# Gated cross-attention block with int8 FFN: order of weight clips and bias additions, split of the second layer norm's statistics, and sharing of the first up tiles

## The diff under test

In the output stage GpSimd clips both weight pieces of a quarter before it adds the output bias to the chunks that follow, and the additions are spread as chunk 2, chunk 3, chunks 4 and 5, chunks 6 and 7 behind the four quarters. ScalarE takes the statistics of chunks 0 and 1, 2 and 3, 4, 5 and 6 behind the four quarters, and chunk 7 at the end, with its three tiles one by one. In chunks 6 and 7 ScalarE takes the statistics of three tiles and VectorE those of one. The standard deviations are taken in two parts, of chunks 0 to 5 and of chunks 6 and 7. In the up stage the first six tiles (before: eight) are rounded on VectorE, and ScalarE scales all six (before: four of eight, GpSimd the other four); tiles 6 and 7 take the path of the later tiles: scale, clip and round on GpSimd, take-off on ScalarE.

```diff
--- before.py
+++ after.py
@@ -993,14 +993,17 @@
             pool.wait_ge(self.w_rounded, 2 * b + s + 1)
             nc.gpsimd.tensor_scalar(self.w[:, s], self.w[:, s], MAGIC + 127.0, MAGIC - 127.0, ALU.min, ALU.max).then_inc(self.w_clipped, 1)
 
+        def bias_x(n):
+
+            pool.wait_ge(self.x_loaded[n % 2], 16 * (n // 2))
+            add_output_bias(nc, k, n % 2).then_inc(self.xb_ready, 1)
+
         pool.sem_inc(self.xb_ready, 2)
-        for b in range(B - 1):
+        for b, chunks in enumerate(((2,), (3,), (4, 5), (6, 7))):
             for s in range(2):
                 clip_w(b, s)
-                pool.wait_ge(self.x_loaded[s], 16 * (b + 1))
-                add_output_bias(nc, k, s).then_inc(self.xb_ready, 1)
-        for s in range(2):
-            clip_w(B - 1, s)
+            for n in chunks:
+                bias_x(n)
 
     def tensor(self, nc, pe, k, banks, free):
         pe.sem_inc(self.projected, 8)
@@ -1023,7 +1026,7 @@
         out = k.w_int[:].rearrange("p i (b n) -> p i b n", b=B)
         nc.scalar.activation(self.spare[:], k.eps[:], ACT.Sqrt)
         act.wait_ge(self.w_inv_ready, 1)
-        for b in range(B):
+        for b, chunks in enumerate(((0, 1), (2, 3), (4,), (5, 6))):
             for s in range(2):
                 act.wait_ge(self.w_loaded[s], 16 * (b + 1))
                 nc.scalar.activation(self.w[:, s], self.w[:, s], ACT.Identity, scale=self.w_inv[:, s:s + 1], bias=k.magic[:, 0:1]).then_inc(self.w_rounded, 1)
@@ -1033,30 +1036,51 @@
                 if b + 1 < B:
                     act.wait_ge(self.w_done, 2 * b + s + 1)
                     self.load_w(act, d, b + 1, s)
-            for s in range(2):
-                self.first_statistics(nc, act, k, 2 * b + s)
-        var = lambda t: self.mv[:].rearrange("p (n t) m -> p n t m", t=4)[:, :, t:t + 2, 1]
-        std = lambda t: self.std[:].rearrange("p (n t) -> p n t", t=4)[:, :, t:t + 2]
-        act.wait_ge(self.squared, TOK // P // 2)
-        nc.scalar.activation(std(0), var(0), ACT.Sqrt, scale=1.0 / D, bias=k.eps[:, 0:1]).then_inc(self.std_ready, 1)
-        act.wait_ge(self.aggr_done, TOK // P // 2)
-        nc.scalar.activation(std(2), var(2), ACT.Sqrt, bias=k.eps[:, 0:1]).then_inc(self.std_ready, 1)
+            for n in chunks:
+                self.first_statistics(nc, act, k, n)
+        var = self.mv[:].rearrange("p (n t) m -> p n t m", t=4)
+        std = self.std[:].rearrange("p (n t) -> p n t", t=4)
+
+        def deviation(first, last):
+
+            many = self.summed_tiles(first)
+            act.wait_ge(self.squared, self.tiles_before(last))
+            nc.scalar.activation(std[:, first:last, 0:many], var[:, first:last, 0:many, 1], ACT.Sqrt, scale=1.0 / D, bias=k.eps[:, 0:1]).then_inc(self.std_ready, 1)
+            act.wait_ge(self.aggr_done, 4 * last - self.tiles_before(last))
+            nc.scalar.activation(std[:, first:last, many:4], var[:, first:last, many:4, 1], ACT.Sqrt, bias=k.eps[:, 0:1]).then_inc(self.std_ready, 1)
+
+        deviation(0, self.LATE)
+        self.first_statistics(nc, act, k, 2 * B - 1)
+        deviation(self.LATE, 2 * B)
         nc.scalar.activation(self.spare[:], k.eps[:], ACT.Gelu)
 
+    LATE = 2 * B - 2
+
+    def summed_tiles(self, n):
+        return 3 if n >= self.LATE else 2
+
+    def tiles_before(self, n):
+        return sum(self.summed_tiles(i) for i in range(n))
+
     def first_statistics(self, nc, act, k, n):
 
 
-        for t in range(2):
-            act.wait_ge(self.x2_ready, 4 * (n + 2) + t + 1)
-            act.wait_ge(self.squared, 2 * n)
-            nc.scalar.activation(self.through[:, t], k.x2[:, 4 * n + t], ACT.Copy, accum_out=self.sums[:, 4 * n + t:4 * n + t + 1]).then_inc(self.summed, 1)
-        for t in range(2):
-            act.wait_ge(self.summed, 2 * n + t + 1)
-            nc.scalar.activation(self.mv[:, 4 * n + t, 0:1], self.sums[:, 4 * n + t:4 * n + t + 1], ACT.Copy, scale=1.0 / D).then_inc(self.mean_ready, 1)
-        for t in range(2):
-            act.wait_ge(self.mean_ready, 2 * n + t + 1)
-            nc.scalar.activation(self.through[:, t], k.x2[:, 4 * n + t], ACT.Square, scale=-1.0, bias=self.mv[:, 4 * n + t, 0:1],
-                                 accum_out=self.mv[:, 4 * n + t, 1:2]).then_inc(self.squared, 1)
+        done = self.tiles_before(n)
+        groups = [(0, 1), (2,)] if n >= self.LATE else [(0, 1)]
+        if n == 2 * B - 1:
+            groups = [(0,), (1,), (2,)]
+        for tiles in groups:
+            for t in tiles:
+                act.wait_ge(self.x2_ready, 4 * (n + 2) + t + 1)
+                act.wait_ge(self.squared, done + tiles[0])
+                nc.scalar.activation(self.through[:, t % 2], k.x2[:, 4 * n + t], ACT.Copy, accum_out=self.sums[:, 4 * n + t:4 * n + t + 1]).then_inc(self.summed, 1)
+            for t in tiles:
+                act.wait_ge(self.summed, done + t + 1)
+                nc.scalar.activation(self.mv[:, 4 * n + t, 0:1], self.sums[:, 4 * n + t:4 * n + t + 1], ACT.Copy, scale=1.0 / D).then_inc(self.mean_ready, 1)
+            for t in tiles:
+                act.wait_ge(self.mean_ready, done + t + 1)
+                nc.scalar.activation(self.through[:, t % 2], k.x2[:, 4 * n + t], ACT.Square, scale=-1.0, bias=self.mv[:, 4 * n + t, 0:1],
+                                     accum_out=self.mv[:, 4 * n + t, 1:2]).then_inc(self.squared, 1)
 
     def weight_scales(self, nc, dve, k):
         dve.wait_ge(self.w_all_ready, 1)
@@ -1069,6 +1093,7 @@
 
         for n in range(2 * B):
             s = n % 2
+            own = self.summed_tiles(n)
             dve.wait_ge(self.xb_ready, n + 1)
 
             def residual(t):
@@ -1078,8 +1103,8 @@
 
             def statistics(t):
                 dve.wait_ge(self.x2_ready, 4 * (n + 2) + t + 1)
-                if t == 2 and n > 0:
-                    dve.wait_ge(self.aggr_done, 2 * n)
+                if t == own and n > 0:
+                    dve.wait_ge(self.aggr_done, 4 * n - self.tiles_before(n))
                 nc.vector.bn_stats(stats[:, t], k.x2[:, 4 * n + t]).then_inc(self.stats_done, 1)
 
             def extrema(t, many):
@@ -1089,27 +1114,27 @@
                                             negate=(m == 1)).then_inc(self.x2_topped, 1)
 
             def aggregate():
-                dve.wait_ge(self.stats_done, 2 * (n + 1))
-                for t in range(2, 4):
+                dve.wait_ge(self.stats_done, 4 * (n + 1) - self.tiles_before(n + 1))
+                for t in range(own, 4):
                     nc.vector.bn_aggr(mv[:, 4 * n + t], stats[:, t]).then_inc(self.aggr_done, 1)
 
             if n < 2 * B - 1:
                 for t in range(4):
                     residual(t)
-                for t in range(2, 4):
+                for t in range(own, 4):
                     statistics(t)
                 extrema(0, 4)
                 aggregate()
             else:
                 for t in range(4):
                     residual(t)
-                    if t >= 2:
+                    if t >= own:
                         statistics(t)
                     if t == 3:
                         aggregate()
                     extrema(t, 1)
 
-        dve.wait_ge(self.std_ready, 2)
+        dve.wait_ge(self.std_ready, 4)
         nc.vector.reciprocal(k.rstd2[:], std[:]).then_inc(self.end_step, 1)
         dve.wait_ge(self.end_step, 1)
         nc.vector.scalar_tensor_tensor(out=k.shift2[:], in0=mv[:, :, 0], scalar=-1.0, in1=k.rstd2[:], op0=ALU.mult, op1=ALU.mult).then_inc(self.end_step, 1)
@@ -1139,16 +1164,16 @@
         par = Params(nc, ctx, "x")
         RING = 4
         ring = [ctx.enter_context(nc.psum_tensor(f"hid{i}", [P, 2, HALF], F32)) for i in range(RING)]
-        odd_scaled = sem("first_odd_tiles_scaled")
         first_scaled, first_rounded, first_quantized = sem("first_tiles_scaled"), sem("first_tiles_rounded"), sem("first_tiles_quantized")
         coef_ready, scaled, clipped = sem("scale_shift_ready"), sem("x_scaled"), sem("x_clipped")
-        rounded, quantized = sem("x_rounded"), sem("x_quantized")
+        limits_ready, rounded, quantized = sem("x_limits_ready"), sem("x_rounded"), sem("x_quantized")
         xq_turned, copied = sem("xq_turned"), sem("xq_copied")
         multiplied, gelu_done, top_step = sem("hidden_multiplied"), sem("gelu_done"), sem("extrema_done")
         stored = [sem(f"gelu_stored{i}") for i in range(NG)]
         block = ctx.enter_context(nc.Block())
 
         SPLIT = 4
+        EARLY = 6
         FLOW = [("T", i) for i in range(PER // 2)]
         for u in range(SPLIT):
             FLOW += [("A", u), ("T", PER // 2 + u)]
@@ -1180,31 +1205,30 @@
                 nc.gpsimd.tensor_tensor(x2, x2, k.b2[:].rearrange("p (o e) -> p o e", o=1).to_broadcast([P, 4, D]), ALU.add)
 
             def scale(i):
-                if i - NX < PER:
+                if 0 <= i - NX < EARLY:
                     pool.wait_ge(first_quantized, i - NX + 1)
-                else:
```

(39 more changed lines are left out.)

## The computation

```python
# x: (4, 1024, 512); ctx: (4, 1024, 512); 16 heads; W1: (2048, 512), W2: (512, 2048)
x = x + tanh(g_xattn) * attention(layernorm(x), ctx, mask)   # with Wq, Wk, Wv, Wo and biases
h = layernorm(x)                       # over the 512 features, eps 1e-5
h = gelu(qlinear(h, W1, b1))
x = x + tanh(g_ffn) * qlinear(h, W2, b2)

def qlinear(x, W, b):
    sx = max((max(x) - min(x)) / 255, 1e-8)            # over the whole tensor
    zx = clip(round(-min(x) / sx) - 128, -128, 127)
    xq = clip(round(x / sx) + zx, -128, 127)
    sw = max(max(abs(W)) / 127, 1e-8)
    wq = clip(round(W / sw), -127, 127)
    return einsum("bsh,oh->bso", xq - zx, wq) * (sx * sw) + b
```

## Where the time went without the edit

| | before |
|---|---|
| time, median of 3 runs | 1517.72 us (1515.02 to 1518.13) |
| span of the profiled execution | 1512.8 us |
| TensorE busy | 1399.2 us (92%) |
| VectorE busy | 1262.4 us (83%) |
| ScalarE busy | 898.5 us (59%) |
| GpSimd busy | 906.9 us (60%) |
| output stage, first matmul to coefficients of the up stage | 1121.3 to 1217.4 us |
| up stage, coefficients to the last extrema | 1217.4 to 1374.3 us |

### Its profile

How to read it: one execution, slowest core, us unless ns; L and a number is a source line. 1 busy time by engine, 2 the same in 40 slices (tenths; PEclk the granted TensorE clock), 3 DMA queues, 4 the chain that set the end, 5 groups by cost and what they waited for, 6 DMA issues and landing times. The chain is left out here.

```text
span 1512.8 us, 34312 instructions
## 1 busy us (share of the span) xinstructions
PE 1399.2 (92%) x14598; PEld 578.3 (38%) x14598; DVE 1262.4 (83%) x1313; ACT 898.5 (59%) x1050; POOL 906.9 (60%) x697
## 2 busy tenths in 40 slices
PE   5999999779999999999999999999989869974997
PEld 2444444323333333333333343333334334431443
DVE  5877777588898989898989898989738889998886
ACT  4333233147777777767777767777764878763453
POOL 6421111068888888888888888888865579900100
PEclk9999999999999999999999999999999979996999
DMA  9665565761253123312331233120028526545885
GB/s 306 203 217 185 173 204 170 188 168 41 57 144 86 45 60 89 85 51 54 89 86 49 55 89 85 43 62 19 16 89 292 197 111 269 232 167 195 291 307 208
DMA packets 126925, 207.11 MB, mean 137 GB/s; under 512 B 11956, under 2 KB 65204, under 8 KB 125248
## 3 DMA queue, kind: packets, MB, share of 16 engines
q1 hardware_dynamic: 117504, 186.68, 39.9%
q10 hardware_dynamic: 5856, 9.44, 1.9%
q0 software_dynamic: 3424, 8.95, 1.8%
HBM read 124.29 MB, written 72.35 MB: 130 GB/s over the span
## 5 line engine op out<-in xcount | busy, mean ns | idle before, releaser
L763 POOL TENSOR_TENSOR x<-x 128x512 f32<-128x512 f32 x512 | 662.3, 1308 | 137.3 <-ACT x L817 133.3
L852 DVE TENSOR_REDUCE row_max<-ring 128x1 f32<-128x1024 f32 x512 | 610.2, 1215 | 79.8 <-PE ring L662 76.7
L817 ACT ACTIVATE x<-ring 128x1024 f32<-128x1024 f32 x512 | 513.9, 1024 | 227.6 <-PE ring L724 226.0
L686 PE MATMUL o_acc<-x,v 128*32 128x512 f32 x2048 | 264.6, 592 | 3.2 <-ACT x L817 2.3
L724 PE MATMUL ring<-ffn_w_int 128*32 128x512 f16 x2560 | 194.7, 380 | 2.5 <-DVE row_max L852 0.3
L662 PE MATMUL ring<-ffn_w_int 128*32 128x512 f16 x2560 | 193.8, 379 | 0.5
L695 PE MATMUL sum_acc<-x,ones 128*32 128x512 f32 x1024 | 132.2, 592 | 1.4 <-POOL x L763 1.4
L662 PE MATMUL ring<-x 128*32 128x512 f16 x1536 | 118.9, 390 | 12.6 <-DVE row_max L852 8.4
L1474 PE MATMUL down<-ffn_w_int,hq 128*128 128x512 bf16 x512 | 115.1, 386 | 16.0 <-ACT hq L1460 16.0
L1262 PE MATMUL hid<-xqT,ffn_w_int 128*128 128x512 bf16 x512 | 118.5, 386 | 9.4 <-ACT xqT L1292 8.3
L724 PEld LDWEIGHTS ring<-ffn_w_int 128*32 128x32 f16 x2560 | 63.0, 96 | 152.7 <-DVE row_max L852 78.1
(11 more groups left out here) (208 smaller groups left out, 2058.6 us busy)
## 6 DMA issues: line engine op xcount, KB each, us to landing
scratch_G<-gelu SPq DMA_DIRECT2D x56, 512.0 KB, 2.6
g_in<-scratch_G SPq DMA_DIRECT2D x28, 1024.0 KB, 5.9
x<-in_ctxT SPq DMA_DIRECT2D x8, 1024.0 KB, 7.2
x<-in_x SPq DMA_DIRECT2D x8, 1024.0 KB, 8.9
v<-scratch_V SPq DMA_DIRECT2D x16, 512.0 KB, 7.8
scratch_V<-x SPq DMA_DIRECT2D x28, 256.0 KB, 3.1
out<-x POOLq DMA_DIRECT2D x7, 1024.0 KB, 7.5
ffn_w_int<-scratch_QH SPq DMA_DIRECT2D x20, 256.0 KB, 4.1
```

The lines of the kernel that those rows point to most:

```text
L686: last = nc.tensor.matmul(oacc[h * DK:(h + 1) * DK], v[buf][:, kt, h * DK:(h + 1) * DK], prob[:, s % 2, h, part], tile_position=(0, h * DK ...
L763: nc.gpsimd.tensor_tensor(pair[:, s % 2, h], prob[:, s % 2, h, 0], prob[:, s % 2, h, 1], ALU.add).then_inc(pair_done, 1)
L817: nc.scalar.activation(prob[:, s % 2, h], ring[slot][:], ACT.Exp, scale=SM_SCALE).then_inc(exp_done, 1)
L852: nc.vector.tensor_reduce(mraw[:, i:i + 1], ring[slot][:], AX.XY, ALU.max).then_inc(max_done, 1)
```

## A guess before measuring

VectorE was taken to set the end, in the output stage and behind the up stage's twelfth gelu; 4.0 us gain less 0.8 us loss gives 3.2 us, from 1517.7 to 1514.5 us, range 1511.5 to 1517.5 us.

## Measured

About level: a run takes 0.22% less time than it did.

| | before | after |
|---|---|---|
| time, median of the runs measured side by side | 1516.96 us | 1513.61 us |
| ratio | | 0.9978 (95% interval 0.9969 to 0.9986) |
| span of the profiled execution | 1512.8 us | 1513.2 us |
| ScalarE busy | 898.5 us | 905.2 us |
| VectorE busy | 1262.4 us | 1258.2 us |

The change makes the kernel 3.35 us faster, 0.22%; the interval is 2.1 to 4.7 us. The profiled executions have spans that differ by 0.4 us the other way: a span can't be used for an effect of this size, while the distance between two instructions inside it can.

What follows compares the result with a forecast made beforehand.

Steps and rivals of the forecast that it cites:

- gain of 4.0 us at the end of the output stage: End of output stage: with ScalarE's weight work over by about 1190 us, the reciprocal comes 4.0 us earlier.
- loss of 0.8 us at the start of the up stage: Up stage: ScalarE's two added take-offs leave 0.7 us, GpSimd's tile 12 perhaps 0.1 us; total loss 0.8 us.
- one-to-one passage: Up stage: VectorE has no idle time from 1252.67 us to 1374.58 us, so a shift of its start moves the end equally.
- 2.69 us of waiting: End of output stage: VectorE's idle time before ScalarE's statistics of the last two chunks, 2.69 us, goes.
- 1.35 us of VectorE's own work: Output stage: VectorE loses two statistics of 0.64 us and two small aggregations, 1.35 us together, in its unbroken stretch.
- the way to the other side: Bias additions behind two clips hold up VectorE, the tail gains nothing, tile 12 is 3 us late: about 1520.5 us; slower 0.08.
- the two tiles more from which ScalarE takes off the rounding constant: Up stage, between first half matmuls: two more take-offs, 0.66 us each net; half disappears in waits, 0.7 us stay.
- GpSimd's tile 12: Up stage: ready only 0.15 us ahead of ScalarE's take-off, it slips about 1.5 us, costing perhaps 0.1 us beyond ScalarE's shift.

## Looking back

### Why the prediction was right, and which of its terms was not

The prediction said 1514.5 us with a range of 1511.5 to 1517.5 us; measured were 1513.61 us. Its account was a gain of 4.0 us at the end of the output stage, a loss of 0.8 us at the start of the up stage, and a one-to-one passage of the rest to the end: 3.2 us in sum, where the measured gain was 3.35 us (2.1 to 4.7). The two places and the direction of both were right. That the sum came so near is in part luck: the loss was over twice the forecast, and the traces show only 1.7 to 2.1 us of net gain.

Distances below are counted inside one trace, from the output stage's first matmul or from the up stage's first instruction (the reduction that writes x_top).

**The cause of the outcome.** ScalarE no longer does its last weight work late. Before, GpSimd's addition for chunk 6 waited for its x from memory until 1182.93 us; behind it in the queue stood the clip of a weight piece, behind that clip ScalarE's rounding of the piece, its statistics of chunks 4 and 5 and its scaling, clipping and rounding of the last quarter. That ended at 1206.0 us, only then could the statistics of the last two chunks begin, and VectorE stood idle for 2.69 us. After, that rounding ends at 1189.2 us. The output-stage part put in alone made the kernel 4.7 us faster (interval 3.0 to 6.5), and its output stage was 4.02 us shorter. With the new order of clips, additions and ScalarE's work, but the old sharing of the statistics, the output stage was 2.95 us shorter. The new sharing put in alone, with the old order, made it 5.79 us longer (1.1 us of that because chunk 6's x came later in that execution) and the kernel 4.1 us slower: ScalarE was the last engine then, and got more to do. Only behind the new order, where VectorE is the last, does the third tile on ScalarE bring its 1.07 us.

**The gain of 4.0 us at the end of the output stage: near, and for the reasons given.** Its two terms were 2.69 us of waiting and 1.35 us of VectorE's own work. With the order alone the reciprocal of the deviations came 2.57 us earlier; the third tile on ScalarE added 1.08 us. With both it came 3.65 us earlier in the kernel with the output-stage part alone and 3.35 us in the kernel after the change. At the stage border 0.37 us were added that the prediction did not have: the next stage opens when all engines have ended, and ScalarE's load of the gelu table with the activation behind it (to 1214.03 us) had been the last of them. That load took 1.28 us in this trace, and the activation that needs the table started right behind it, 1.3 us after the last use of the old table. The Trainium skill, ScalarE: Activation LUTs, section "What ACT_TABLE_LOAD costs", gives about 1.28 us for the load too, but 2.66 us for the whole switch with a drain, which this trace doesn't show. Measured at the up stage's first instruction the gain is 3.69 us in this pair of profiles.

It was forecast that the additions behind two clips might hold up VectorE in the middle chunks, as the way to the other side. They did: VectorE waited 6.57 us for chunk 4, and its first addition for chunk 7 came at 1200.58 us where one statistic and one aggregation less would have had it at about 1199.8 us (before 1200.46 us, less 0.7). Most of that wait was made up for by the slack of the following chunks, about 0.7 us were not (0.3 us less in the two other executions with this output stage). Moving chunk 4's addition ahead of the clips did not win these back: the wait went to chunk 6 and the reciprocal came 5.0 us later.

**The loss of 0.8 us at the start of the up stage: the term that was mis-sized.** It is 2.01 us in the trace (38.34 to 40.35 us from x_top to the first extrema of four gelus, the instruction behind which VectorE has no idle time), 2.4 us in two other kernels with this up stage, and the up-stage part put in alone made the kernel 1.4 us slower (0.0 to 2.7). The prediction counted the two tiles more from which ScalarE takes off the rounding constant, with 0.7 us left of them; 0.51 us stand there, between the first half matmul (which needs the first four tiles) and the first one that needs all eight tiles (7.49 to 8.00 us).

It missed what came ahead of them: GpSimd, freed from four scalings, reaches its first addition of the rounding constant at 1215.93 us, in the middle of the first four roundings on VectorE. The roundings of tiles 1 and 3 then take 1.26 us in place of 0.47 us, and with the instruction behind it each of these two tiles costs VectorE about 0.95 us more. Tile 0 gives back 0.47 us: its rounding had taken 0.95 us beside GpSimd's four scalings, and takes 0.48 us now. So the first half matmul starts 1.50 us later after x_top. Before the change the same collisions fell on tiles 4 and 6, which that matmul doesn't need. With GpSimd's addition in another form of instruction, only one of the first four roundings was slow, with 0.82 us, and the delay fell from 1.50 to 0.12 us.

The Trainium skill, SBUF — State Buffer, section "Who interferes with whom", states a mechanism: a VectorE tensor_scalar that uses both its ports and a GpSimd instruction exclude each other, and the one that started first keeps the ports for its whole length. The rows of the change agree in kind: at VectorE's start 0.97 us of GpSimd's 1.09 us were left, and VectorE lost 0.79 us. Beside the other form they don't: 1.45 us of GpSimd's 1.56 us were left, and VectorE lost only 0.35 us.

**GpSimd's tile 12: its cost was right by luck.** The forecast was a slip of about 1.5 us with nearly no cost, although the margin before was 0.15 us and ScalarE was to come only 0.7 us later. This tile, which ScalarE takes off ahead of the ninth gelu, was ready 33.02 us after x_top for 31.17 us, 1.85 us later, and it cost nothing only because the missed collisions made ScalarE 2.0 us later too: tile 12 was 0.3 us early. With ScalarE later by the 0.51 us of the take-offs alone, it would have waited about 1.2 us for this tile (an estimate: 1.85 less 0.15 less 0.51). So avoiding the collisions without making GpSimd faster would win back only about 0.3 us; no run tested that. That GpSimd's margin is real was shown by the kernel whose additions took 1.49 us each in place of 1.04 us: ScalarE waited 3.53 us for that tile, the first extrema of four gelus came 3.57 us later than with the change, and the whole gain was gone (ratio to before 1.0001, interval 0.9991 to 1.0011).

**The one-to-one passage: right up to the down stage.** The start of the first extrema of four gelus and the start of the down stage moved by the same 1.68 us, and with the output-stage part alone the whole shift was there as well. In the two traces where those extrema started latest (135.0 and 137.2 us after the output stage's first matmul, before the change 131.3 us), VectorE had one more wait of 0.3 us on the way, and the stretch took 122.29 us in place of 121.91 us.

**What stays open.** The traces account for less than the measured gain. The two profiles give 1.7 us up to the down stage. Taking the distances of all kernels that share a part, the output stage was 93.4 us with the old code (93.00 and 93.82) and 89.1 us with the new (89.27, 88.98, 88.98), and the passage to the extrema of four 38.4 us with the old up stage and 40.6 us with the new: net 2.1 us, just at the edge of the measured interval of 2.1 to 4.7 us. The down stage, whose code is the same in all kernels, took 130.8 to 135.8 us from its first instruction to its last additions. In this pair of profiles it took 2.0 us more after the change, so the traces show no lasting gain there. Whether the other 1.2 us are chance of the measurement or an effect of the change was not tested.

### What to carry to other kernels

Where a chain of conversions runs beside the main work through two engines, look for a load that it doesn't need: here weights stood behind the additions for x only because they share GpSimd's queue, and the end of the stage followed the arrival of x (with chunk 6's addition 0.8 us later, the reciprocal came 0.8 us later). Move work to an engine only once it is no longer the one that ends last; the same move made the output stage 1.07 us shorter behind the new order and 5.79 us longer without it. When work is taken off the front of an engine's queue, see what now runs there and beside what: two additions of GpSimd that came earlier cost more than the two activations that had been counted. And when a part that comes later hides another's delay, removing the first brings out the second.

### What the runs showed of the hardware

- GpSimd's addition of one constant to a 128x512 f32 tile took 1.49 us as a tensor_scalar with one operation and 1.04 us as a tensor_tensor with a broadcast column, while its tensor_scalar with two operations (min and max, or multiply and add by columns) took 0.77 us in the same stretch. The simpler form was the slowest.
- VectorE's rounding of a 128x512 f32 tile beside that tensor_tensor took 1.26 us, beside GpSimd's scalings (tensor_scalar with two operations) 0.95 us, beside the one-operation tensor_scalar 0.82 us, and alone 0.47 us. GpSimd's own additions there took 1.09 and 1.56 us.
- ScalarE's load of the gelu table took 1.28 us, and the activation behind it started 1.3 us after the square roots of the old table had ended.
- Statistics of one 128x512 tile on ScalarE in three dependent steps took 1.9 us when the tile was taken by itself and 1.5 us a tile in pairs.
